# A nearest-neighbour search unrolled, with column terms sent for two chunks and products in pieces of 1,024 columns

### What does this kernel compute?

```python
def lap_mul(A, x):
    d = 1.0 / jnp.sqrt(jnp.sum(A, axis=-1))
    return d[:, None] * (A @ (d[:, None] * x))
# x: 8192 x 128, A: 8192 x 8192, fp32, k = 4
z = leaky_relu(lap_mul(A, x) @ W1 + b1, 0.1)
sq = jnp.sum(z * z, axis=-1)
d2 = jnp.maximum(sq[:, None] + sq[None, :] - 2.0 * (z @ z.T), 0.0)
S = jnp.exp(-jnp.sqrt(d2 + 1e-10) / 2.0)
S = jnp.where(ranks_of(S) < 4, S, 0.0)        # the 4 nearest of each row
out = lap_mul(S + A, x) @ W2 + b2
result = layernorm(x + out)
```

### What was edited?

The loops of the search are written out, so that each block has its own instructions. TensorE sends the column terms of two chunks (four matmuls) at once, after both earlier chunks have been copied, then the inner products of the one and the other chunk, and then one piece of 1,024 columns, where there were two of 512. There are two buffers for the cast pieces in place of four, each twice as long. TensorE reads z in place, so ScalarE's staging copies go; VectorE writes its eight values and places where they are kept, so its three small copies for each block go; its work for a group of eight blocks is spread between passes, and the scaling of x by the inverse roots moves to GpSimd.

```diff
-    PIECES = 8
+    PIECES = 4
+    PB = PIECES // HALF
+    PCOLS = SB // PB
...
-        upper_pieces = [at("upper_piece0", 6 * ROWS + SB * WORD, [P, BANK], fp32r),
-                        at("upper_piece1", 6 * ROWS + (SB + BANK) * WORD, [P, BANK], fp32r),
-                        at("upper_piece2", E + (HCOLS + 3 * SB + 4 * P) * WORD, [P, BANK], fp32r),
-                        sb("upper_piece3", [P, BANK], fp32r)]
+        upper_pieces = [at("upper_piece0", 6 * ROWS + SB * WORD, [P, PCOLS], fp32r),
+                        at("upper_piece1", E + (HCOLS + 3 * SB) * WORD, [P, PCOLS], fp32r)]
+        UP = len(upper_pieces)
...
 # GpSimd
+            def scale_x(g):
+                pool.wait_ge(s_xg, g * 16 + 16)
+                pool.wait_ge(s_deg, g * 3 + 3)
+                v = x_y2[:, :].rearrange("p (b f) -> p b f", f=F)
+                nc.gpsimd.tensor_tensor(v, v, d2[:, g * PER:(g + 1) * PER].unsqueeze(2).to_broadcast([P, PER, F]),
+                                        ALU.mult).then_inc(s_y2, 1)
...
+            for w in range(2 * BEHIND):
+                if w > 0 and w % PERIOD == 0:
+                    lower_y2(w // PERIOD, 0)
                 lower_pieces(w)
+                if w > 0 and w % PERIOD == 0:
+                    lower_y2(w // PERIOD, 1)
+                if w % PER == PER - 1:
+                    scale_x(w // PER + 1)
...
 # ScalarE
+            def search(t):
+                if t >= 2:
+                    act.wait_ge(s_at, t - 1)
+                w, g = t - LAG, t // PER - 1
+                for q in range(PER // 2):
+                    for c in (2 * q, 2 * q + 1):
+                        act.wait_ge(s_chunk, t * PER + c + 1)
+                        nc.scalar.copy(scores[t % 2][:, c * SB:(c + 1) * SB],
+                                       score_ps[:, c % 2 * SB:(c % 2 + 1) * SB]).then_inc(s_evac, 1)
+                    if w >= 0:
+                        for i in range(w * PIECES + q * PB + PB, w * PIECES + q * PB + 2 * PB):
+                            if i < 2 * BEHIND * PIECES:
+                                upper_piece(i // PIECES, i % PIECES)
...
 # VectorE
-                nc.vector.tensor_copy(gate[:, 0:1], ones[:, :])
-                nc.vector.max(top[:, p, :], scores[p][:, :]).then_inc(s_top, 1)
+                nc.vector.max(top[:, t, :], scores[t % 2][:, :]).then_inc(s_top, 1)
...
 # TensorE
+            def column_terms(chunks):
+                for n in range(chunks[0] * (SB // BANK), (chunks[-1] + 1) * (SB // BANK)):
+                    grp = 32 * (n % 4)
+                    nc.tensor.matmul(score_ps[:, n % 4 * BANK:(n % 4 + 1) * BANK], ones_bf[grp:grp + 3, :],
+                                     neg_half_sq[grp:grp + 3, n // 4 * BANK:(n // 4 + 1) * BANK],
+                                     start=True, stop=False)
+
+            def inner_products(t, c):
+                for i, (still, moving) in enumerate(((z_h, z_h), (z_h, z_l), (z_l, z_h))):
+                    for n in range(c * (SB // BANK), (c + 1) * (SB // BANK)):
+                        last = nc.tensor.matmul(score_ps[:, n % 4 * BANK:(n % 4 + 1) * BANK],
+                                                still[:, t * P:(t + 1) * P], moving[:, n * BANK:(n + 1) * BANK],
+                                                start=False, stop=(i == 2))
+                last.then_inc(s_chunk, 1)
+
+            def search(t):
+                for q in range(PER // 2):
+                    if t + q > 0:
+                        pe.wait_ge(s_evac, t * PER + 2 * q)
+                    column_terms((2 * q, 2 * q + 1))
+                    for c in (2 * q, 2 * q + 1):
+                        inner_products(t, c)
+                    if t >= LAG:
+                        for i in range(q * PB, q * PB + PB):
+                            piece(t - LAG, i)
...
```

More of the change, by code:

```diff
@@ L106, in resnorm_graph_kernel @@
         neg_half_sq = at("neg_half_sq", E + (HCOLS + 2 * SB) * WORD, [P, N // 4], bf16)
-        z_stage_h = at("z_stage_h", E + (HCOLS + 3 * SB) * WORD, [P, 2, P], fp32r)
-        z_stage_l = at("z_stage_l", E + (HCOLS + 3 * SB + 2 * P) * WORD, [P, 2, P], fp32r)
         conv2_t = at("conv2_t", E + ROWS, [P, N])
@@ L152, in resnorm_graph_kernel @@
         sq = sb("sq", [P, BLOCKS])
-        best = sb("best", [P, BLOCKS, K])
-        sim = best
-        near = sb("near", [P, BLOCKS, K], u32)
+        top = sb("top", [P, BLOCKS, 8])
+        top_at = sb("top_at", [P, BLOCKS, 8], u32)
+        best = sim = top[:, :, 0:K]
+        near = top_at[:, :, 0:K]
         small = sb("small", [P, 4, PER])
         dist = sb("dist", [P, 2, PER, K])
-        top = sb("top", [P, 2, 8])
-        top_at = sb("top_at", [P, 2, 8], u32)
-        gate = sb("gate", [P, 1])
         stat = sb("stat", [P, 4, PER])
@@ L215, in resnorm_graph_kernel @@
         s_sqld = sem("sq_rows_landed")
-        s_zst = sem("z_blocks_staged")
         s_chunk = sem("score_chunks_in_psum")
@@ L220, in resnorm_graph_kernel @@
         s_at = sem("tops_located")
-        s_kept = sem("tops_kept")
         s_dist = sem("distance_steps")
@@ L308, in load_quarters @@
                     if not (isinstance(w, int) and w == 0):
-                        sp.wait_ge(s_piece, w * PIECES + 2 * b - 6)
+                        sp.wait_ge(s_piece, w * PIECES + (PB * (b + 1) - PIECES))
                     half = (w - gg * PERIOD) * SUPERS - h * (SUPERS - 1) + gg * 2
@@ L366, in _ @@
             sp.wait_ge(s_y2st, 16 * SUPERS)
-            sp.wait_ge(s_kept, 2 * BLOCKS)
+            sp.wait_ge(s_at, BLOCKS)
             sp.dma_start(y2_late[:, :].rearrange("p (s b f) -> p s b f", f=F, b=PER),
@@ L425, in lower_pieces @@
                 for i in range(PIECES):
-                    b, at_c = i // 2, ds(i % 2 * BANK, BANK)
+                    b, at_c = i // PB, ds(i % PB * PCOLS, PCOLS)
                     pool.wait_ge(s_upiece, w * PIECES + i + 1)
                     nc.gpsimd.tensor_tensor(lower_quarters[:, b, at_c], quarters[:, b, at_c],
-                                            upper_pieces[i % 4][:, :].bitcast(fp32), ALU.subtract
+                                            upper_pieces[i % UP][:, :].bitcast(fp32), ALU.subtract
                                             ).then_inc(s_lpiece, 1)
+            def scale_x(g):
[4 more added lines that the diff above has]
+                                        ALU.mult).then_inc(s_y2, 1)
             def lower_y2(gg, h):
@@ L435, in lower_y2 @@
                                         ALU.subtract).then_inc(s_y2l, 1)
+            scale_x(0)
             lower_y2(0, 0)
             lower_y2(0, 1)
[L439 to L446, removed]
-                lower_pieces(w)
-            pool.wait_ge(s_kept, 2 * BLOCKS)
+            for w in range(2 * BEHIND):
+                if w > 0 and w % PERIOD == 0:
+                    lower_y2(w // PERIOD, 0)
+                lower_pieces(w)
+                if w > 0 and w % PERIOD == 0:
+                    lower_y2(w // PERIOD, 1)
+                if w % PER == PER - 1:
+                    scale_x(w // PER + 1)
+            scale_x(SUPERS - 1)
+            pool.wait_ge(s_at, BLOCKS)
             pool.wait_ge(s_y2st, 16 * SUPERS)
@@ L529, in upper_piece @@
             def upper_piece(w, i):
[L530 to L534, removed]
+                if i % PB == 0:
+                    act.wait_ge(s_quarter[i // PB], w * 16 + 16)
+                if w * PIECES + i >= UP:
+                    act.wait_ge(s_piece, w * PIECES + i + 1 - UP)
+                nc.scalar.copy(upper_pieces[i % UP][:, :], quarters[:, i // PB, i % PB * PCOLS:(i % PB + 1) * PCOLS]
                                ).then_inc(s_upiece, 1)
@@ L539, in upper_y2 @@
                 nc.scalar.copy(y2_h[:, h, :], y2_now[:, h, :]).then_inc(s_y2h, 1)
[L541 to L563, removed]
+            def distance_root(g):
                 act.wait_ge(s_dist, g * 2 + 2)
                 nc.scalar.activation(dist[:, 0], dist[:, 0], ACT.Sqrt).then_inc(s_exp, 1)
+            def similarity(g):
                 act.wait_ge(s_exp, g * 2 + 1)
                 nc.scalar.activation(dist[:, 1], dist[:, 0], ACT.Exp, scale=-0.5).then_inc(s_exp, 1)
-                act.wait_ge(s_deg, g * 4 + 2)
+            def degree_root(g):
+                act.wait_ge(s_deg, g * 3 + 2)
@@ L569, in similarities @@
                 nc.scalar.activation(small[:, 1, :], small[:, 0, :], ACT.Sqrt).then_inc(s_deg_root, 1)
[L571 to L601, removed]
@@ L602, in _ @@
-            searches(2 * BEHIND - 2, last=True)
-            similarities(SUPERS - 1)
+            def search(t):
[11 more added lines that the diff above has]
+                                upper_piece(i // PIECES, i % PIECES)
+                    if q == 2 and w > 0 and w % PERIOD == PERIOD - 1 and w + 1 < 2 * BEHIND:
+                        upper_y2(w // PERIOD + 1, 0)
+                    if q == 2 and w > 0 and w % PERIOD == 0:
+                        upper_y2(w // PERIOD, 1)
```

(147 more changed lines are left out.)

### What did one profiled run look like?

The page is one execution under the profiler, slowest core; times in us unless marked ns, Lnnn a source line. Parts: engine busy times, 40 slices in busy tenths (PEclk is TensorE's granted clock), DMA queues, the critical chain, the costliest instruction groups (busy, mean ns, idle before and its releaser), DMA issues.

```text
span 3022.7 us, 27505 instructions
## 1 busy us (share of the span) xinstructions
PE 2717.9 (90%) x9604; PEld 1609.7 (53%) x9604; DVE 2286.4 (76%) x988; ACT 1037.2 (34%) x1272; POOL 812.2 (27%) x702
## 2 busy tenths in 40 slices
PE   0246789999999988889999999999999989999998
PEld 0123334444687765546666666666666644444444
DVE  5888888765688777999898999999998950445334
ACT  0000000000566664455666666666666620000000
POOL 0000000000000000005454544555544515775510
PEclk9867899999999999999999999999999999999999
DMA  9999999887689960013333433333333369998984
GB/s 403 389 389 389 406 410 399 331 302 278 247 331 361 349 243 9 0 49 93 102 116 100 124 98 111 105 111 113 102 115 103 121 262 345 360 365 334 341 333 154
DMA packets 95454, 702.14 MB, mean 232 GB/s; under 512 B 12716, under 2 KB 26076, under 8 KB 61980
## 3 DMA queue, kind: packets, MB, share of 16 engines
q1 hardware_dynamic: 85884, 680.13, 59.9%
q0 software_dynamic: 9504, 21.22, 2.2%
HBM read 692.83 MB, written 8.47 MB: 232 GB/s over the span
## 4 chain that ended last, share of the span: by engine, by line
PE 56%; DVE 7%; DMA 2%; SPq 0%; ACT 0%; issue 0%; POOL 0%; DVEq 0%; ACTq 0%
PE score_ps L1032 23%; PE prod_ps L911 16%; PE prod_ps L1049 10%; PE score_ps L1024 5%; DVE top_at L754 3%; DVE top L750 3%; PE prod_ps L979 2%; DMA late_ring<-adj_tiles 1%; PE score_ps L1092 0%; PE score_ps L1083 0%; DMA whole_ring<-adj_tiles 0%; DMA y_rows<-x_y 0%; SPq L376 0%; PE score_ps L970 0%; DVE lower_ring L694 0%
## 5 line engine op out<-in xcount | busy, mean ns | idle before, releaser
L428 POOL TENSOR_TENSOR lower_quarters<-quarters,upper_piece 128x512 fp32r<-128x512 f32 x416 | 538.8, 1295 | 532.0 <-ACT upper_piece L534 531.0
L911 PE MATMUL prod_ps<-ring,y 128*128 128x512 f32 x1152 | 522.0, 616 | 112.1 <-DMA ring<-adj_tiles 90.9
L634 DVE TENSOR_TENSOR col_acc<-col_acc,ring 128x4096 f32<-128x4096 f32 x112 | 495.6, 4425 | 120.7 <-DMA ring<-adj_tiles 119.9
L911 PE MATMUL prod_ps<-late_ring,y_late 128*128 128x512 f32 x1024 | 443.7, 594 | 3.4 <-DMA late_ring<-adj_tiles 3.4
L911 PEld LDWEIGHTS prod_ps<-ring,y 128*128 128x128 f32 x1152 | 227.0, 198 | 400.3 <-issue 378.5
L1032 PE MATMUL score_ps<-z_h,z_stage_h 128*128 128x512 f32 x1024 | 378.8, 451 | 0.0
L550 ACT COPY scores_odd<-score_ps 128x1024 f32<-128x1024 f32 x256 | 258.9, 1013 | 266.1 <-PE score_ps L1032 236.2
L550 ACT COPY scores_even<-score_ps 128x1024 f32<-128x1024 f32 x256 | 258.8, 1013 | 251.1 <-PE score_ps L1032 235.9
L1032 PE MATMUL score_ps<-z_l,z_stage_h 128*128 128x512 f32 x1024 | 324.4, 398 | 0.0
L911 PEld LDWEIGHTS prod_ps<-late_ring,y_late 128*128 128x128 f32 x1024 | 194.0, 191 | 243.0 <-issue 241.6
L1032 PE MATMUL score_ps<-z_h,z_stage_l 128*128 128x512 f32 x1024 | 320.3, 394 | 0.0
(11 more groups left out here) (118 smaller groups left out, 2415.3 us busy)
## 6 DMA issues: line engine op xcount, KB each, us to landing
ring<-adj_tiles SPq DMA_DIRECT2D x128, 2048.0 KB, 9.7
late_ring<-adj_tiles SPq DMA_DIRECT2D x76, 2048.0 KB, 9.0
whole_ring<-adj_tiles SPq DMA_DIRECT2D x56, 2048.0 KB, 8.5
quarters<-adj_tiles SPq DMA_DIRECT2D x208, 512.0 KB, 4.0
x_y<-x_part SPq DMA_DIRECT2D x12, 512.0 KB, 3.6
y<-x_part SPq DMA_DIRECT2D x1, 4096.0 KB, 14.3
work<-d_row POOLq DMA_DIRECT2D x8, 512.0 KB, 7.9
y_rows<-x_y SPq DMA_DIRECT2D x8, 512.0 KB, 5.4
```

The lines of the kernel that those rows point to most:

```text
L428: nc.gpsimd.tensor_tensor(lower_quarters[:, b, at_c], quarters[:, b, at_c], upper_pieces[i % 4][:, :].bitcast(fp32), ALU.subtract).then_in ...
L634: nc.vector.tensor_tensor(col_acc[:, :], col_acc[:, :], ring_slot(n, h), ALU.add).then_inc(s_summed, 1)
L911: last = nc.tensor.matmul(prod_ps[:, ds((m % 2) * SB + c * BANK, BANK)], stationary(b), moving(b * SB + c * BANK), start=start and b == 0, ...
```

### How long did it take before?

| | |
|---|---|
| time, median of 3 runs | 3026.67 us (3024.44 to 3032.18) |
| profiled execution, its own time | 3024.51 us |
| its span | 3022.7 us |
| TensorE busy | 2717.9 us, 90% |
| VectorE busy | 2286.4 us, 76% |
| ScalarE busy | 1037.2 us, 34% |
| GpSimd busy | 812.2 us, 27% |
| granted TensorE clock, mean | 0.963 |

### Faster or slower?

The edit saved 3.1% of the run time.

The kernel now takes 2931.81 us (median, 2929.8 to 2935.01), beside 3025.56 us for the kernel before. The ratio is 0.9688, with a 95% interval of 0.967 to 0.9707.

A forecast was written before the change was run, and what follows sets the result against it. TensorE paced the last 52 blocks at 1,082 us; with GpSimd's longer chain, 4 x 4.78 x 52 = 994 us, a gain of about 88, some 4 given back: 2,943 us, range 2,912 to 2,985.

The forecast's parts named there:

- TensorE paces the last 52 blocks, and VectorE stays just under it: In the search's last 52 of 64 blocks, TensorE takes 20.8 us a block; VectorE some 18.3 us, not the bound.
- Four column terms take the time of two: Before a pair's inner products on TensorE, four column terms in four row groups take 0.32 us, as two did.
- One stretch of 0.32 us and two switches of about 0.1 leave the pair: On TensorE in the last 52 blocks, a pair of chunks falls from 5.20 to about 4.7 us.
- The longer subtraction makes GpSimd late: In the last 52 blocks, GpSimd's subtraction grows from 1.30 to 2.6 us; two pairs take 9.55 us, 4.78 each.
- The first 12 blocks, paced by VectorE, change by a few us: In the search's first 12 of 64 blocks, VectorE sets the pace and the time changes by a few us.
- Scaling the rows on GpSimd and taking the roots on ScalarE between the copies give back 4 us: In the search, row scaling on GpSimd and ScalarE's square roots between copies lose some 4 us of the gain.
- The way to a slower kernel: In the last 52 blocks, casts wait for the previous piece's products: 5.3 us a pair, 3,047 us total; slower 0.03.

### Why was the prediction right, and where its terms were off?

The main cause of the measured 94 us: in the blocks that run beside the second product, TensorE meets the column terms once per pair of chunks and not twice, and has enough products behind the second chunk to cover its copy. Two chunks with their products took 5.19 us of TensorE before and 4.76 after (block times of 20.77 and 19.04 us over four), and 51 steps of 1.73 us are 88.0 of the 92.1 us by which the spans differ. Taken apart, neither half does it: with everything new but TensorE's old order the kernel took 3015.9 us, with shared column terms and 512 columns of products behind each chunk 3013.0, with the large piece and column terms per chunk 3011.7; together 2931.8.

- TensorE paces the last 52 blocks, and VectorE stays just under it: right. With VectorE relieved and the loops written out, but TensorE's old order, the pair took 5.19 us as before; in the kernel after, VectorE waited 31.9 us of 600 (from 1700 to 2300 us) for copies of scores.
- Four column terms take the time of two: right, 0.32 us from their start to the first inner product, both before and after. That agrees with the Trainium skill, "TensorE: Matmul & The Clock Gate", section "Part 3: Packing small matmuls — row/col tiling", by which small matmuls in different row groups run at the same time.
- One stretch of 0.32 us and two switches of about 0.1 leave the pair: right in the sum. A run with the second stretch put back took 5.17 us a pair, one without it and without a wait 4.65, so the stretch costs 0.52. The prediction didn't say what the switches belong to: they are 0.09 us in front of the column terms and 0.11 behind. Between the pieces and the inner products, which all use 128 rows, there is no gap, so that merging the pieces saves no switch.
- The longer subtraction makes GpSimd late: right in the mechanism, and lucky in the size. The prediction followed the chain of copy, cast, subtraction and piece over two pairs, 9.55 us, so 4.78 a pair; measured were 9.49, pairs of 4.81 and 4.68 in turn, 4.75 on the mean. Its terms missed both ways. The subtraction of 1,024 columns takes 2.41 us, not 2.6, and from the start of the copy to the end of the subtraction the sum has 4.7, where the prediction's own estimates, 2.0 and 2.6, make 4.6. Against that the copy starts 3.40 us into its pair, not 3.35, the subtraction 2.03 after it, the piece 0.06 behind GpSimd's end, and the piece takes 1.59 in the late pair, not 1.5. With the subtraction alone put right, the sum would have given 9.36 us, two pairs of 4.68, and no loss to GpSimd. With the piece cut into two of 512 in the same place, the wait went, the pair took 4.65 us and the kernel 2912.6. So the large piece costs 19 us that the order of the products doesn't need. The Trainium skill, "GPSIMD Engine Reference", section "3.1 Elementwise — side-by-side cycle accounting", has 4,497 ns for a two-input add of 2,048 fp32; half of it, as an estimate, would be 2.25 us, and the 2.41 measured here decides.
- That the second chunk's copy must be covered has no price in the prediction, and it is what ties the two halves of the change together. With one piece of 512 columns behind the second chunk, TensorE was through with its products 0.5 us before the column terms could start; they started 0.06 us after the end of the copy, and almost the whole saving went back: 5.14 us a pair.
- The first 12 blocks, paced by VectorE, change by a few us: right in size, wrong in what paces them. They gained 6.9 us, of which 5.2 are the group work that had stood between two VectorE passes. But with no piece behind the second chunk the copy paces them now: TensorE waits 1.10 us in each pair, and a block takes 17.84 us. With column terms per chunk and the rest of the change, VectorE paced them at 17.42 us. So in eleven such steps the shared column terms cost 4.6 us.
- Scaling the rows on GpSimd and taking the roots on ScalarE between the copies give back 4 us: on the side of caution. Of the blocks beside the second product only three took longer than their neighbours, 19.64 to 19.69 us and not 19.0, some 2 us together; there GpSimd has, beside the scaling, two subtractions of 1.28 us for the weights of the next products. Blocks with the scaling alone took 18.97 to 19.05 like the others. After the last block 2.7 us were lost; four kernels with the same end and other orders of the search lost 0.7 to 2.2 there, so part of it may be scatter, and which of the moved steps lost the rest wasn't tried.
- The way to a slower kernel, that a cast can't start before the piece before is multiplied, did not happen: a cast starts at 2051.39 us, while the last products of the piece before, started at 2051.20, still run. With two buffers a cast waits only for the piece two before.

The predicted 2,943 us is 11 above the measured 2931.8 us: 8 of it in the first blocks and the end, where the prediction gave back 4 and the kernel gained 4. The other 3 are the time before from which the sum starts, 1.1 us above the later median, and the scatter between runs.

### What carries over to other kernels?

Before an operation is shared between two steps, look at what its wait then covers: here the shared start waits for both copies, so the work behind the second chunk must be at least as long as its copy. Where there was none, in the first 12 blocks, sharing cost 0.42 us a block. Where a large block is wanted only for its place in the order, keep the place and cut the block, so that a slower engine can hand over its first half sooner. Where two changes go together, run each alone: these two were worth 3 to 4 us each beside the unrolled loops, close to the scatter of the runs, and 84 together.

### What did the runs show of the hardware that was not expected?

- In this kernel the cost of a switch on TensorE hangs on what is switched. From products of 128 rows to others of 128 rows, with other operands and another PSUM tile, the step stayed at 0.23 us for a matmul of 512 columns. Into the column terms of 3 rows in bf16 it was 0.09 us longer.
- Behind the column terms the first two products took 0.57 us in place of 0.46. That is not the column terms' own: behind a wait for GpSimd, straight after inner products, the first two products of a piece took 0.57 us too. In both places the load of the weights starts with the products, and mostly some 0.2 us ahead of them. Whether this is the whole reason was not tried. So a piece that started 0.02 us late cost 0.13 us here.
- GpSimd's lateness showed in every other pair, 4.81 and 4.68 us, and not as a small equal delay in each.
